# An embedding tower in which the one-hot look-ups, the dot products and the end of the batch are laid out anew

### Which function is being tuned?

```python
e = jnp.stack([tbl_0[ids[:, 0]], ..., tbl_26[ids[:, 26]]], axis=1)      # 512 x 27 x 128
z = einsum('bnd,bmd->bnm', e, e), the 351 pairs i < j of each sample
h = jnp.concatenate([z, dense_ctx], axis=1)                             # 512 x 367
h = jnp.maximum(h @ W_top1 + b_top1, 0.0)                               # 367 x 512
h = jnp.maximum(h @ W_top2 + b_top2, 0.0)                               # 512 x 256
y = h @ W_top3                                                          # 256 x 1
```

### What does the change do?

- Twelve tables are looked up on TensorE instead of eleven, and 15 are gathered. The batches of tables are 1, 1, 2, 2, 2, 2, 2 in size instead of 1, 2, 2, 2, 2, 2. The numbers of the rows sought (`ids_onehot`) are laid out for all 128 partitions ahead of the launch, and each batch's are loaded before its table, which comes in two halves.
- The look-ups write into three pairs of PSUM banks in rotation, and one ScalarE instruction stores a pair. The last batch is looked up in two halves of 256 samples, and the dot products of the first tile stand among the look-ups of its second half.
- A dot-product matmul takes one sample: 32 columns of weights, 27 columns of data, and a 32-partition strip of PSUM, `32 * q` for `q` from 0 to 3 in turn. There are 512 of them instead of 128. The whole tile's dot products lie in one pair of PSUM banks, and VectorE's transposes read them there; the copies of the dot products to SBUF (`store_gram`, on VectorE and ScalarE) are gone. Each tile is computed in four parts of 32 samples.
- For the last tile, the last group of four tables is read through one joined table: each of its four gathers brings 32 samples of all four tables, and the dot products of these samples follow each gather.
- `z` of the last tile is packed in two parts, and its layers add up over the three chunks of `z` in turn, with the work of ScalarE shared with VectorE.
- TensorE starts with 5 full matmuls and 52 small ones instead of 15 full ones.
- The order of TensorE's and ScalarE's work behind the look-ups is written out.

```diff
-BATCH_SIZES = [1, 2, 2, 2, 2, 2]
+BATCH_SIZES = [1, 1, 2, 2, 2, 2, 2]
...
-GROUPS = [(s, min(4, GATHERED - s)) for s in range(0, GATHERED, 4)]
+GROUPS = [(0, 4), (4, 4), (8, 3), (11, 4)]
+NG = len(GROUPS)
+JOINED_FIRST, JOINED = GROUPS[-1]
+JOINED_START = [sum(VOCAB[f] for f in SLOT_TABLE[JOINED_FIRST:JOINED_FIRST + n]) for n in range(JOINED)]
...
-WARMUP = 15
...
+WARMUP = 5
+WARMUP_TILES = 52
...
+ACT_TILES = (7, 14, 22, 30, 38, 46, 54, 62)
...
-        lookup_bank = [bank[0:2], bank[6:8]]
-        gram_bank = bank[0:2]
+        distance = sb("distance", [P, BATCH * B])
+        one = sb("one", [P, 1])
+        pair = [ctx.enter_context(nc.psum_tensor(f"pair{i}", [P, 2, 512], F32)) for i in range(4)]
+        bank = [pair[i // 2][:, i % 2, :] for i in range(8)]
+        lookup_pair = [pair[0], pair[3], pair[1]]
+        last_lookup_pair = [pair[0], pair[1]]
+        gram = [pair[3], pair[0]]
         rows_bank = bank[4:6]
         zT_bank = bank[2]
-        h1_bank = [bank[3], bank[6]]
-        h2_bank = [bank[7], bank[3]]
-        y_bank = bank[7]
-        distance = sb("distance", [P, BATCH * B])
-        one = sb("one", [P, 1])
+        h1_bank = [bank[3], bank[2]]
+        h2_bank = [bank[6:8], bank[0:2]]
+        y_bank = [bank[6], bank[0]]
+        last_zT_bank = [bank[2], bank[4], bank[5]]
+        last_h1_bank = [bank[3], bank[6], bank[2], bank[7]]
+        last_y_bank = bank[4]
...
+            load_ids(0, 2)
+            load_half(0, 1)
+            load_half(1, 0)
+            load_half(1, 1)
+            load_ids(2, 3)
+            load_half(2, 0)
+            load_half(2, 1)
+            sp.dma_start(idx_raw[:, :], ids_joined).then_inc(raw_idx_loaded, 16)
+            for n in range(3, BATCHES):
+                load_ids(n, n + 1)
+                for half in range(2):
+                    sp.wait_ge(lo_made, 2 * (half + 1) if n == 3 else 2 * (n - 2) + half + 1)
+                    load_half(n, half)
...
+                    if t == TILES - 1 and g == NG - 1:
+                        pool.wait_ge(joined_idx_made, 1)
+                        for part in range(PARTS):
+                            pool.indirect_dma_start(
+                                out=rows[t % 2][:, s0 + part, :], out_offset=None, in_=joined[:, :],
+                                in_offset=bass.IndirectOffsetOnAxis(ap=idx_joined[:, part:part + 1], axis=0),
+                            ).then_inc(joined_gathered[part], 16)
+                        continue
...
+                slot, size = GATHERED + BATCH_START[n], BATCH_SIZES[n]
+                nc.scalar.copy(eT[:, :, slot:slot + size],
+                               lookup_pair[n % 3][:, 0:size, :].rearrange("p s b -> p b s")).then_inc(batch_stored_act, 1)
+            def store_last(half):
+                act.wait_ge(onehot_used, TILES_BEFORE_LAST + CHUNKS * (half + 1))
+                slot = GATHERED + BATCH_START[LAST]
+                nc.scalar.copy(eT[:, half * B // 2:(half + 1) * B // 2, slot:slot + BATCH],
+                               last_lookup_pair[half][:, :, 0:B // 2].rearrange("p s b -> p b s")).then_inc(batch_stored_act, 1)
...
+            def store_joined(part):
+                n = NG * TILES - 1 + part
+                act.wait_ge(rows_turned, n + 1)
+                b0 = (TILES - 1) * P + part * SLOT
+                nc.scalar.copy(eT[:, b0:b0 + SLOT, JOINED_FIRST:JOINED_FIRST + JOINED],
+                               rows_bank[n % 2][:, 0:P].rearrange("p (s b) -> p b s", b=SLOT)).then_inc(rows_stored, 1)
...
-                nc.vector.transpose(long[:, :, 0:32], gram[t % 2][:, HALF + 1:F, :]).then_inc(blocks_long, 1)
+                nc.vector.transpose(long[:, :, 0:32].rearrange("p k (h g) -> p k h g", h=2),
+                                    by_feature[:, HALF + 1:F]).then_inc(blocks_long, 1)
                 dve.wait_ge(blocks_long, t + 1)
-                nc.vector.transpose(short[:, :, 0:32], gram[t % 2][:, HALF:0:-1, :]).then_inc(blocks_short, 1)
+                nc.vector.transpose(short[:, :, 0:32].rearrange("p k (h g) -> p k h g", h=2),
+                                    by_feature[:, HALF:0:-1]).then_inc(blocks_short, 1)
...
+            for part, (k0, k1) in enumerate(((0, 5), (5, HALF))):
+                nc.vector.transpose(long[:, k0:k1, 0:32].rearrange("p k (h g) -> p k h g", h=2),
+                                    by_feature[:, HALF + 1 + k0:HALF + 1 + k1]).then_inc(blocks_long, 1)
+                dve.wait_ge(blocks_long, TILES + part)
+                nc.vector.transpose(short[:, k0:k1, 0:32].rearrange("p k (h g) -> p k h g", h=2),
+                                    by_feature[:, HALF - k0:HALF - k1:-1]).then_inc(blocks_short, 1)
+                dve.wait_ge(blocks_short, TILES + part)
+                nc.vector.tensor_copy(z[:, TILES - 1, F * k0:F * k1].rearrange("p (k n) -> p k n", n=F),
+                                      long[:, k0:k1, 0:F]).then_inc(z_packed, 1)
...
+            def lookup_last(half, c):
+                i = TILES_BEFORE_LAST + CHUNKS * half + c
+                u = 2 * LAST + c // HALF_CHUNKS
+                pe.wait_ge(onehot_made_act if i in ACT_TILES else onehot_made_dve, made_count(i))
+                if half == 0 and c % HALF_CHUNKS == 0:
+                    pe.wait_ge(lo_made, u + 1)
+                if c == 0:
+                    pe.wait_ge(batch_stored_act, LAST - 2 if half == 0 else LAST)
+                for j in range(BATCH):
+                    hot = ring_tile(i)[:, j * (B // 2):(j + 1) * (B // 2)]
+                    acc = last_lookup_pair[half][:, j, 0:B // 2]
+                    k = j * HALF_COLS + c % HALF_CHUNKS * D
+                    nc.tensor.matmul(acc, table_hi[u % UNITS][:, k:k + D], hot, start=(c == 0), stop=False)
+                    last = nc.tensor.matmul(acc, table_lo[u % UNITS][:, k:k + D], hot,
+                                            start=False, stop=(c == CHUNKS - 1))
+                last.then_inc(onehot_used, 1)
...
-            def dot_products(t):
-                pe.wait_ge(rows_stored, NG * (t + 1))
-                if t == 0:
-                    pe.wait_ge(padding_zeroed, 1)
-                    pe.wait_ge(batch_stored_act, BATCH_START[-2])
-                    pe.wait_ge(batch_stored_dve, 1)
-                for r in range(ROUNDS):
-                    n = ROUNDS * t + r
-                    if n >= 2:
-                        pe.wait_ge(gram_stored_dve, 2 * (n - 1))
-                        pe.wait_ge(gram_stored_act, 2 * (n - 1))
-                    for i in range(Q):
-                        b0 = t * P + (Q * r + i) * Q
-                        last = nc.tensor.matmul(
-                            gram_bank[n % 2][:, i * Q * F:(i + 1) * Q * F].rearrange("p (s j) -> p s j", j=F),
-                            eT[:, b0:b0 + Q, :].rearrange("p s j -> p (s j)"), eT[:, b0:b0 + Q, 0:F],
-                            start=True, stop=True)
+            def turn_joined(part):
+                n = NG * TILES - 1 + part
+                pe.wait_ge(joined_gathered[part], 16)
+                pe.wait_ge(rows_stored, n - 1)
+                nc.tensor.transpose(rows_bank[n % 2][:, 0:P], rows[(TILES - 1) % 2][:, JOINED_FIRST + part, :],
+                                    ident[:, :]).then_inc(rows_turned, 1)
+            def dot_products(t, part):
+                if t == TILES - 1:
+                    pe.wait_ge(rows_stored, NG * TILES + part)
+                elif part == 0:
+                    pe.wait_ge(rows_stored, NG * (t + 1))
+                    if t == 0:
+                        pe.wait_ge(padding_zeroed, 1)
+                        pe.wait_ge(batch_stored_act, LAST + 1)
+                    elif t >= 2:
+                        pe.wait_ge(y_stored, t - 1)
+                    if t == TILES // 2:
+                        pe.wait_ge(padding_zeroed, 2)
+                        pe.wait_ge(batch_stored_act, LAST + 2)
+                for g in range(PART * part, PART * (part + 1)):
+                    for q in range(Q):
+                        b = t * P + g * Q + q
+                        last = nc.tensor.matmul(gram[t % 2][32 * q:32 * q + 32, g // 16, g % 16 * F:(g % 16 + 1) * F],
+                                                eT[:, b, :], eT[:, b, 0:F], start=True, stop=True)
+                if part == PARTS - 1:
                     last.then_inc(gram_ready, 1)
...
+            def turn_last_z(c):
+                k0, k = KC[c]
+                pe.wait_ge(z_packed, TILES + (c > 0))
+                nc.tensor.transpose(last_zT_bank[c][0:k, 0:P], z[:, TILES - 1, k0:k0 + k], ident[:, :]
+                                    ).then_inc(z_turned, 1)
+            def last_layer1(c):
+                k = KC[c][1]
+                pe.wait_ge(last_zT_stored[c], 1)
+                if c == 0:
+                    pe.wait_ge(y_stored, TILES - 1)
+                for n in range(C1):
```

(262 more changed lines are left out.)

312 lines of the change are left out of this document (144 added, 168 removed).

### What does the profiler show before the change?

How to read it: one execution, slowest core, us unless ns; L and a number is a source line. 1 busy time by engine, 2 the same in 40 slices (tenths; PEclk the granted TensorE clock), 3 DMA queues, 4 the chain that set the end, 5 groups by cost and what they waited for, 6 DMA issues and landing times.

```text
span 120.6 us, 1929 instructions
## 1 busy us (share of the span) xinstructions
PE 111.2 (92%) x714; PEld 97.8 (81%) x714; DVE 75.8 (63%) x144; ACT 77.9 (65%) x141; POOL 67.8 (56%) x71
## 2 busy tenths in 40 slices
PE   5986699999999999998899399999999999999993
PEld 5973377888888888886899399999899998999790
DVE  4485996999979989524467767742567425676000
ACT  4037546739499796882967847796667966674442
POOL 2477877687777876776777777677770000000000
PEclk9999855999999999999999999999999999999999
DMA  1897877484799831121211212121121000000000
GB/s 35 265 387 201 361 250 272 87 324 160 204 273 314 207 93 46 52 60 44 67 48 50 58 44 69 45 57 52 44 65 27 0 0 0 0 5 0 0 5 1
DMA packets 5949, 12.88 MB, mean 107 GB/s; under 512 B 2372, under 2 KB 3012, under 8 KB 5300
## 3 DMA queue, kind: packets, MB, share of 16 engines
q1 hardware_dynamic: 3604, 8.16, 19.7%
q0 software_dynamic: 2048, 4.20, 13.2%
q10 hardware_dynamic: 288, 0.39, 1.2%
HBM read 12.75 MB, written 0.00 MB: 106 GB/s over the span
## 4 chain that ended last, share of the span: by engine, by line
PE 82%; DMA 7%; DVE 5%; ACT 3%; issue 1%; SPq 1%; ACTq 0%; DVEq 0%
PE bank L503 26%; PE bank L470 16%; PE bank L472 16%; PE bank L535 9%; DMA table_raw<-packed 7%; PE bank L550 6%; PE bank L484 5%; DVE table_lo L375 2%; DVE onehot L385 2%; PE bank L558 2%; PE bank L516 1%; ACT table_hi L255 1%; ACT eT L284 1%; ACT h L317 1%; ACT gram L296 1%
## 5 line engine op out<-in xcount | busy, mean ns | idle before, releaser
L237 POOL DMA_INDIRECT rows<-table,idx x64 | 67.0, 1047 | 22.1 <-issue 18.9
L470 PE MATMUL bank<-onehot,table_hi 128*128 128x512 f32 x88 | 36.5, 415 | 3.1 <-DVE onehot L385 2.6
L472 PE MATMUL bank<-onehot,table_lo 128*128 128x512 f32 x88 | 36.0, 409 | 0.0
L503 PE MATMUL bank<-eT 128*128 128x108 f32 x256 | 32.3, 278 | 0.1
L385 DVE TENSOR_SCALAR onehot<-ids_all,rowidf 128x1024 fp32r<-128x1024 int16 (+1 forms) x43 | 28.5, 708 | 5.6 <-PE bank L472 4.0
L503 PEld LDWEIGHTS bank<-eT 128*128 128x128 f32 x256 | 30.0, 191 | 2.2 <-DVE gram L395 0.7
L395 DVE COPY gram<-bank 32x108 f32<-32x108 f32 x64 | 21.5, 335 | 16.1 <-PE bank L503 14.7
L296 ACT COPY gram<-bank 32x108 f32<-32x108 f32 x64 | 21.7, 338 | 12.1 <-PE bank L503 10.8
L470 PEld LDWEIGHTS bank<-onehot,table_hi 128*128 128x128 f32 x88 | 17.5, 198 | 8.1 <-DVE onehot L385 3.6
L284 ACT COPY eT<-bank 128x512 f32<-128x512 f32 x16 | 16.7, 1073 | 6.9 <-PE bank L484 6.9
L472 PEld LDWEIGHTS bank<-onehot,table_lo 128*128 128x128 f32 x88 | 17.5, 199 | 3.6
(11 more groups left out here) (27 smaller groups left out, 47.3 us busy)
## 6 DMA issues: line engine op xcount, KB each, us to landing
table_raw<-packed SPq DMA_DIRECT2D x5, 1024.0 KB, 5.1
ids_all<-ids_onehot SPq DMA_DIRECT2D x5, 256.0 KB, 5.7
rows<-table,idx POOLq DMA_INDIRECT x64, 2.6
w_sb<-w SPq DMA_DIRECT2D x2, 512.0 KB, 8.1
table_raw<-packed ACTq DMA_DIRECT2D x1, 256.0 KB, 6.0
table_raw<-packed SPq DMA_DIRECT2D x1, 256.0 KB, 5.7
w_sb<-w SPq DMA_DIRECT2D x1, 222.0 KB
ids_all<-ids_onehot ACTq DMA_DIRECT2D x1, 128.0 KB, 4.9
```

The source lines that it names most:

```text
L237: pool.indirect_dma_start(out=rows[t % 2][:, s, :], out_offset=None, in_=tables[s][:, :], in_offset=bass.IndirectOffsetOnAxis(ap=idx[:, t, ...
L470: nc.tensor.matmul(acc[:, :], table_hi[u % UNITS][:, j, cols], hot, start=(c == 0), stop=False)
L472: last = nc.tensor.matmul(acc[:, :], table_lo[u % UNITS][:, j, cols], hot, start=False, stop=(c == CHUNKS - 1))
L503: last = nc.tensor.matmul(gram_bank[n % 2][:, i * Q * F:(i + 1) * Q * F].rearrange("p (s j) -> p s j", j=F), eT[:, b0:b0 + Q, :].rearrange ...
```

### What were the times without the change?

| What | us |
|---|---|
| Time, median of 3 runs | 121.8 (120.23 to 121.88) |
| The profiled execution's own time | 122.49 |
| Its span, first to last instruction | 120.6 |
| PE busy | 111.2 |
| PE weight loads busy (beside the matmuls) | 97.8 |
| ScalarE busy | 77.9 |
| VectorE busy | 75.8 |
| GpSimd busy | 67.8 |
| Mean granted clock of TensorE | 0.972 of full speed |

### Faster or slower?

The edit saved 10.0% of the run time.

The kernel after takes 109.41 us (median of 4 runs, 108.68 to 112.06) beside 121.84 us before; the ratio is 0.900 with a 95% interval of 0.888 to 0.912. The profiled execution took 109.34 us, its span is 106.8 us. The profiled execution of the kernel before had its look-ups between 15.4 and 20.7 us at the lower clock; its quickest runs, of 120.2 us, have a mean granted clock of 1.0 and so no such stretch, which makes a difference of the two spans up to 2.2 us too large.

What follows compares the result with a forecast made beforehand. TensorE was taken to set the end; its terms, +3.7 - 11 - 3.5 - 1.5 - 0.4 + 1.5, sum to -11 us, taking 121.8 to about 110.5 us, range 101 to 119 us.

Steps and rivals of the forecast that it cites:

- The dot products: TensorE's 1,024 small instructions of 27 columns, 24.5 ns each by columns, with some overlap: 20 us instead of 31, 11 us less.
- The gaps: TensorE's wait for first stores (1.2 us) and 66.22 to 69.44 us, filled by the interleaved order: about -3.5 us.
- The twelfth table: Look-ups on TensorE: 16 more look-up matmuls at 0.23 us each, +3.7 us.
- the steadier supply: Look-ups on TensorE: some run at 0.43 instead of 0.23 us; tables arriving more steadily should save about 1.5 us.
- Four transposes fewer: TensorE's transposes: four of them dropped, saving 0.4 us.
- The end: Last tile's packing, hidden before, stands bare at the close of the kernel: about +1.5 us.
- The floor of the gathers: 60 gathers at 1.34 us end near 84 us; some 12 us of work behind them keeps this bound below 100 us.
- The way to the other side: Small dot-product instructions do not overlap, some 45 ns per pair instead of 20: 46 us, kernel about 137 us; slower 0.13.

### Why was the prediction right, and which terms were off?

The predicted 110.5 us (101 to 119) stands beside 109.4 us, and the sign and the place of the gain were right. The main cause is shown: dot products in small matmuls that take turns among the four 32-column strips of TensorE. With wide matmuls put back alone (they write over one another, so that `z` holds other numbers and only the time can be used) the new kernel took 118.8 us, and with the small ones in an order that keeps neighbours in one strip 118.6 us, against 109.4 us; so some 9 of the 12.4 us come from the strips working beside each other. Two things had to be changed with it: with the copies of the dot products to SBUF kept, the small matmuls made the old kernel slower (123.3 us, beside 121.1 us), and with the dot products of a tile in one stretch the new kernel took 113.3 us.

- **The dot products, put at 20 us instead of 31: mis-sized.** They take 13.2 us of busy time, before 32.3. The step reckoned 24.5 ns for an instruction of 27 columns and "some overlap". Without overlap 28 ns were measured, with it 12.3 ns. The Trainium skill, "TensorEngine Tiling (Array Packing)", section Key Properties, says that different tiles can load weights and multiply in parallel; the two orders show it, at a factor of 2.3.
- **The gaps, put at 3.5 us saved: the step that failed.** It counted the wait for the first stores (1.2 us) and the whole stretch from 66.22 to 69.44 us in which the first tile was copied, packed and turned. But TensorE turned gathered rows in a part of that stretch; its idle time in the two was 2.6 us (0.8 and 1.8). Nearly all of this is gone: 0.4 us of the wait for stores is left, and `z` of the first tile is turned without a wait. But new idle time stands in their place, 2.4 us within the dot products and 1.5 us in look-ups and layers beside them, that ends with no semaphore; TensorE idles 12.1 us in all, before 9.4. It is the supply of instructions. The stops come at distances of 126 to 128 pairs of weight load and matmul, or two to four times that. In the old kernel with small matmuls and transposes from PSUM they took 10.7 us, and 2.3 us once its matmuls were slowed by keeping neighbours in one strip; in the dot products of the new kernel they rose from 2.4 to 6.8 us when the dot products of a tile were strung together. The queue that brings instructions moved 12 packets and 0.20 MB after, 6 packets and 0.10 MB before, and the traces hold the time of every packet, 16,384 bytes each: in the five kernels with such stops, all 24 stops of over 0.25 us ended 1.2 to 1.5 us behind the end of one. What fills this last stretch no run shows. The Trainium skill, "Runtime: NRT & Kernel Launch", section Instruction fetch mechanics, says that instructions are refilled in blocks of 256; the distance of 128 pairs agrees. It calls the cost of a boundary "mostly hidden"; the measurement decides: with wide matmuls alone it was hidden here too (no such stop in the kernel before), but among the small ones a stop took up to 2.3 us.
- **The twelfth table, put at +3.7 us, and the steadier supply, put at -1.5 us.** The look-ups come at the same 0.23 us, and the 256-column ones at 0.12 us: 160 and 64 of them make about 44 us, 4 us more. The supply gave more than reckoned. Look-ups begin at 6.9 instead of 8.4 us and wait 0.3 us between batches instead of 2.6 us. That is 3.7 us, so the table was nearly free. No run tells which of the new loads, batches and the shorter start brought this. The stretch at the lower clock, on which the step rested, does not come in every execution of the old kernel and is no part of this.
- **Four transposes fewer, put at -0.4 us: not so.** From the start of one instruction to the start of the next, the 60 transposes of gathered rows take 7.1 us, as the 64 did.
- **The end, put at +1.5 us: mis-sized.** The bare packing and the first copies cost 1.8 us from 95.4 to 97.2, but then the layers of the last tile run from 97.2 to 106.8 us, 9.6 us instead of 7.5: the first eight matmuls come 0.26 us apart instead of 0.116, at the lower clock, which makes 1.2 us, and the second part of `z` is turned and copied within the layer. With the dot products of a tile in one stretch the clock was full at this place, and the same eight took 1.16 us instead of 2.08. Together the end costs about 3.9 us.
- **The floor of the gathers below 100 us: held.** The last gather ends at 86.2 us (84 forecast), and TensorE waits for none.
- **The way to the other side, 45 ns a pair and 137 us: not so.** Pairs that do not overlap cost 28 ns, and the kernel then took 118.6 us, still not slower than before.

Add up, with work counted from the start of one TensorE instruction to the start of the next and idle time apart: the work of the dot products -18.8 us (31.5 before, 12.7 after), the stops and waits in them +3.2, start and look-ups +0.4, the two gaps -2.6, stops in look-ups and layers +1.5, the end +3.9, other layers and transposes among the small matmuls +0.9, in all -11.5 us. The lower clock in the profiled run of before adds some 2.2 us to this, and the spans differ by 13.8 us; the quickest runs of the two kernels, 120.2 and 108.7 us, differ by 11.5 us. The forecast of -11 us came out so near by luck in part: an overlap that was put 7.8 us too low paid for idle time that was not foreseen and for a longer end.

### What carries over to other kernels?

Small products of many samples belong on TensorE's column strips in turn, q = 0, 1, 2, 3: the same instructions strip by strip gain nothing (118.6 against 109.4 us). Take the consumer along, since a copy per strip undid the gain in the old kernel (123.3 us). Do not string many such pairs together; put longer matmuls between, or the engine waits for its instructions: stops took 3.9 us with 128 pairs at a time, 7.8 us with 256. When a profile shows idle time on an engine that nothing ended, count the instructions between two such stops, and compare the times of the instruction queue's packets.

### What did the runs show that was not expected?

- A weight load and a 32 by 27 float32 matmul came every 12.3 ns with strips in turn, every 28 ns in one strip; in a long stretch with strips in turn, stops included, the worst tile had one every 30 ns (256 in 7.7 us).
- Idle time on TensorE is paid twice. In the old kernel with small matmuls and copies the granted clock stood at 0.50 and 0.51 of full speed, the lower of its two levels, from 60 to 80 us, behind stretches of 27-column matmuls with waits, and a kernel whose engine had less to do took 2.2% longer. In the old kernel without the copies the mean clock was 0.66 from 60 to 70 us with strips in turn and long stops, and 1.00 there with neighbours in one strip and short stops.
